# One normalisation of x instead of two, and a different split of the eight-bit feed-forward over the engines

### What does this kernel compute?

```python
def _layernorm(x, axis=-1, eps=1e-05):
    m = jnp.mean(x, axis=axis, keepdims=True)
    v = jnp.var(x, axis=axis, keepdims=True)
    return (x - m) / jnp.sqrt(v + eps)
...
    def act_quant_fake(x):
        scale = 127.0 / jnp.clip(jnp.max(jnp.abs(x), axis=-1, keepdims=True), 1e-05)
        return jnp.clip(jnp.round(x * scale), -128.0, 127.0) / scale
    def bitlinear(x, w, b):
        dqx = act_quant_fake(x)
        dqw = weight_quant_fake(w)
        return jnp.einsum('btd,hd->bth', dqx, dqw) + b
    h = layernorm(x, ln1_g, ln1_b)
    h = bitlinear(h, w1, b1)
    h = jax.nn.gelu(h, approximate=False)
    h = layernorm(h, ln2_g, ln2_b)
    h = bitlinear(h, w2, b2)
...
x = x + _L2_ffn_ref(_layernorm(x, axis=-1), ...)
```

### What does the change do?

The stage's x is normalised once: the variance v gives 1/sqrt(v(1+eps) + eps*eps) on GpSimd, which is the product of both deviations, and the first normalisation with its statistics goes. The clips of the rounded values go, on VectorE (x) and on GpSimd (hidden). Of the hidden layer's normalisation VectorE keeps the centring with the gain; ScalarE multiplies by the deviation, GpSimd adds the shift. The rounding of the hidden layer goes from VectorE to GpSimd. VectorE's order in the body changes: bias of the next hidden layer ahead of scale_x, the result of the previous batch behind it.

```diff
 def quantise_steps(dve, q, buf, source, p, n):
-    def rounding():
-        dve.wait_ge(level_done, n + 1)
-        for t in range(NT):
-            dve.tensor_scalar(source[:, t, :], source[:, t, :], buf.scale[:, t:t + 1], ROUND, ALU.mult, ALU.add
-                              ).then_inc(rounded, 1)
...
-            def clip_x(m, p):
-                dve.wait_ge(s.rounded_a, NT * (m + 1))
-                dve.tensor_scalar(g.xn[p][:, :, :], g.xn[p][:, :, :], *limits).then_inc(s.clipped_a, 1)
+            def round_x(m, p):
+                dve.wait_ge(s.level_a, m + 1)
+                for t in range(NT):
+                    dve.tensor_scalar(g.xn[p][:, t, :], g.xn[p][:, t, :], g.quant_a.scale[:, t:t + 1], ROUND,
+                                      ALU.mult, ALU.add).then_inc(s.rounded_a, 1)
...
-            def normalise_hidden(n, p):
+            def centre_hidden(n, p):
...
-                dve.wait_ge(s.rstd_h, n + 1)
-                dve.wait_ge(s.gain_h, NT * (n + 1))
-                for t in range(NT):
-                    h = hid[p][:, t, :]
-                    dve.scalar_tensor_tensor(out=h, in0=h, scalar=g.rstdh[:, t:t + 1], in1=cfg.shift2,
-                                             op0=ALU.mult, op1=ALU.add).then_inc(s.shift_h, 1)
...
             def body(n, p):
...
                 gather_hidden(n, p)
                 gather_x()
-                normalise_hidden(n, p)
-                apply_x()
-                gather_x2()
+                centre_hidden(n, p)
+                centre_x()
+                if has(n, 1):
+                    bias(n + 1, 1 - p)
+                scale_x()
                 if has(n, -1):
                     final(n - 1, 1 - p)
-                if has(n, 1):
-                    bias(n + 1, 1 - p)
+                peak_x()
                 dve.wait_ge(s.shift_h, NT * (n + 1))
-                for step in (peak_h, centre_x, guard_h, scale_x, reciprocal_h, peak_x, level_h, guard_x, round_h,
-                             reciprocal_x, level_x, round_x):
+                for step in (peak_h, guard_x, guard_h, reciprocal_x, reciprocal_h, level_x, level_h):
                     step()
-                if has(n, 2):
-                    clip_x(n + 2, p)
+                if nxx:
+                    round_x(n + 2, p)
...
         @block.gpsimd
...
+                for t in range(NT):
+                    pool.wait_ge(s.scaled_h, NT * n + t + 1)
+                    pool.tensor_tensor(out=hid[p][:, t, :], in0=hid[p][:, t, :], in1=cfg.shift2,
+                                       op=ALU.add).then_inc(s.shift_h, 1)
                 if has(n, 2):
-                    front_pool(pool, s, g, cfg, n + 2)
-
-                wait_apart(pool, s.rounded_b, NT * (n + 1))
-                pool.tensor_scalar(hid[p], hid[p], *limits).then_inc(s.clipped_b, 1)
+                    ln_pool(pool, s, g, 0, n + 2, twice=True)
+                wait_apart(pool, s.level_b, n + 1)
+                for t in range(NT):
+                    pool.tensor_scalar(hid[p][:, t, :], hid[p][:, t, :], g.quant_b.scale[:, t:t + 1], ROUND,
+                                       ALU.mult, ALU.add).then_inc(s.rounded_b, 1)
...
         @block.scalar
...
+            def scale_hidden(n, p):
+                act.wait_ge(s.rstd_h, n + 1)
+                for t in range(NT):
+                    act.wait_ge(s.gain_h, NT * n + t + 1)
+                    act.activation(hid[p][:, t, :], hid[p][:, t, :], ACT.Copy, scale=g.rstdh[:, t:t + 1]
+                                   ).then_inc(s.scaled_h, 1)
...
             def body(n, p):
+                scale_hidden(n, p)
                 if has(n, 1):
                     gelu(n + 1, 1 - p)
-                act.wait_ge(s.clipped_b, n + 1)
+                act.wait_ge(s.rounded_b, NT * (n + 1))
                 act.activation(ints_b, hid[p], ACT.Identity, bias=g.minus_round[:, :]).then_inc(s.low_b, 1)
```

More of the change, by code:

```diff
@@ L2545, in quantise_steps @@
 def quantise_steps(dve, q, buf, source, p, n):
-    peak_done, guard_done, recip_done, level_done, rounded = q
+    peak_done, guard_done, recip_done, level_done = q
     def peak():
@@ L2565, in level @@
                           ).then_inc(level_done, 1)
-    def rounding():
-        dve.wait_ge(level_done, n + 1)
-        for t in range(NT):
-            dve.tensor_scalar(source[:, t, :], source[:, t, :], buf.scale[:, t:t + 1], ROUND, ALU.mult, ALU.add
-                              ).then_inc(rounded, 1)
-    return peak, guard, reciprocal, level, rounding
+    return peak, guard, reciprocal, level
 def quantised_feed_forward(nc, g, name, cfg):
@@ L2585, in quantised_feed_forward @@
     with ExitStack() as ctx:
-        s = sem_space(nc, ctx, name, LN_SEMS + " low_a at_full at_ready hidden_full biased geled clipped_a clipped_b "
-                      "stats_h mean_h veps_h rstd_h gain_h shift_h low_b bt_full bt_ready out_full "
+        s = sem_space(nc, ctx, name, LN_SEMS + " low_a at_full at_ready hidden_full biased geled "
+                      "stats_h mean_h veps_h rstd_h gain_h scaled_h shift_h low_b bt_full bt_ready out_full "
                       "residual_added target_ready " + " ".join(f"{x}_{k}" for k in "ab" for x in Q.split()))
-        qa = (s.peak_a, s.guard_a, s.recip_a, s.level_a, s.rounded_a)
-        qb = (s.peak_b, s.guard_b, s.recip_b, s.level_b, s.rounded_b)
+        qa = (s.peak_a, s.guard_a, s.recip_a, s.level_a)
+        qb = (s.peak_b, s.guard_b, s.recip_b, s.level_b)
         sb, two = scratch(nc, ctx)
@@ L2596, in quantised_feed_forward @@
         AT, HB, BT, OUT = g.bank[0], g.bank[1:5], g.bank[5], g.bank[6:8]
-        limits = (ROUND + 127.0, ROUND - 128.0, ALU.min, ALU.max)
         block = ctx.enter_context(nc.Block())
@@ L2651, in prologue @@
                         step()
-                    clip_x(m, m)
+                    round_x(m, m)
                 bias(0, 0)
             def body(n, p):
-                steps = ln_steps(dve, s, g, cfg, n + 2, p) if has(n, 2) else [lambda: None] * 5
-                gather_x, apply_x, gather_x2, centre_x, scale_x = steps
+                nxx = has(n, 2)
+                steps = ln_steps(dve, s, g, cfg, n + 2, p) if nxx else [lambda: None] * 3
+                gather_x, centre_x, scale_x = steps
+                peak_h, guard_h, reciprocal_h, level_h = quantise_steps(dve, qb, g.quant_b, hid[p], p, n)
+                peak_x, guard_x, reciprocal_x, level_x = quantise_x(n + 2, p) if nxx else [lambda: None] * 4
                 gather_hidden(n, p)
                 gather_x()
-                normalise_hidden(n, p)
-                apply_x()
-                gather_x2()
+                centre_hidden(n, p)
[3 more added lines that the diff above has]
+                scale_x()
                 if has(n, -1):
                     final(n - 1, 1 - p)
-                if has(n, 1):
-                    bias(n + 1, 1 - p)
-                peak_h, guard_h, reciprocal_h, level_h, round_h = quantise_steps(dve, qb, g.quant_b, hid[p], p, n)
-                peak_x, guard_x, reciprocal_x, level_x, round_x = (quantise_x(n + 2, p) if has(n, 2)
-                                                                   else [lambda: None] * 5)
+                peak_x()
                 dve.wait_ge(s.shift_h, NT * (n + 1))
-                for step in (peak_h, centre_x, guard_h, scale_x, reciprocal_h, peak_x, level_h, guard_x, round_h,
-                             reciprocal_x, level_x, round_x):
+                for step in (peak_h, guard_x, guard_h, reciprocal_x, reciprocal_h, level_x, level_h):
                     step()
-                if has(n, 2):
-                    clip_x(n + 2, p)
+                if nxx:
+                    round_x(n + 2, p)
             per_batch(dve, prologue, body, lambda: final(B - 1, 1))
@@ L2695, in body @@
                                    op=ALU.add).then_inc(s.residual_added, 1)
-            per_batch(pool, lambda: (front_pool(pool, s, g, cfg, 0), front_pool(pool, s, g, cfg, 1)), body)
+            per_batch(pool, lambda: [ln_pool(pool, s, g, 0, m, twice=True) for m in range(2)], body)
         @block.scalar
@@ L2701, in integers_x @@
             def integers_x(m, p):
-                act.wait_ge(s.clipped_a, m + 1)
+                act.wait_ge(s.rounded_a, NT * (m + 1))
                 act.activation(ints_a, g.xn[p][:, :, :], ACT.Identity, bias=g.minus_round[:, :]).then_inc(s.low_a, 1)
@@ L3185, in build @@
         quantised_feed_forward(nc, g, "net4", record(
-            source=g.X, residual=g.X, target=g.X, norms=[(None, None, None), (row("L2_ffn_ln1_g"), row("L2_ffn_ln1_b"), None)],
+            source=g.X, residual=g.X, target=g.X, norms=[(row("L2_ffn_ln1_g"), row("L2_ffn_ln1_b"), None)],
             w1=w1q, b1=row("L2_ffn_b1"), gain2=row("L2_ffn_ln2_g"), shift2=row("L2_ffn_ln2_b"), w2=w2q,
```

### What did one profiled run look like?

One profiled execution on the slowest core, in us unless ns is written; L12 is line 12 of the kernel. 1 busy time (PEld: TensorE's weight loads), 2 busy tenths in 40 slices (PEclk: granted clock), 3 DMA queues, 4 the chain that ended last, 5 costly groups with the idle time before them and its releaser, 6 DMA issues. The chain is left out here.

```text
span 2775.0 us, 53058 instructions
## 1 busy us (share of the span) xinstructions
PE 1989.3 (72%) x17181; PEld 1294.4 (47%) x17188; DVE 1756.9 (63%) x4496; ACT 923.7 (33%) x1929; POOL 987.9 (36%) x1765
## 2 busy tenths in 40 slices
PE   3888867649996777777638898888675112499956
PEld 1555544446664444444327566676443111267632
DVE  2666657654444565555413799737676999678759
ACT  0333333222221444444414344440232222255421
POOL 3343321110000677777734344463110233244320
PEclk8999978859997899999869799999787555599959
DMA  3000000000000001100100000000000000000000
GB/s 121 1 0 0 1 1 1 1 0 0 0 0 27 9 17 18 19 17 16 18 15 0 11 1 0 1 0 30 1 0 1 0 0 0 1 1 0 0 3 28
DMA packets 21387, 25.16 MB, mean 9 GB/s; under 512 B 3168, under 2 KB 17184, under 8 KB 21152
## 3 DMA queue, kind: packets, MB, share of 16 engines
q1 hardware_dynamic: 21280, 23.79, 3.6%
HBM read 13.04 MB, written 2.10 MB: 5 GB/s over the span
## 5 line engine op out<-in xcount | busy, mean ns | idle before, releaser
L977 DVE TENSOR_REDUCE negmax<-bank 128x2 f32<-128x512 f32 x256 | 164.5, 685 | 102.7 <-PE bank L1204 102.4
L1913 POOL TENSOR_TENSOR E<-E,recips 128x512 f32<-128x512 f32 x128 | 133.8, 1045 | 239.9 <-DVE recips L1872 239.8
L1065 POOL TENSOR_TENSOR prob<-prob 128x256 f32<-128x256 f32 x256 | 192.6, 783 | 0.0
L160 POOL TENSOR_SCALAR veps<-mv 128x2 f32<-128x2 f32 x192 | 43.8, 228 | 403.4 <-DVE mv L191 400.9
L1125 ACT ACTIVATE prob<-bank 128x512 f32<-128x512 f32 x256 | 132.2, 603 | 134.7 <-PE bank L1227 134.7
L378 POOL TENSOR_SCALAR_AFFINE_SELECT prob<-prob 128x256 f32<-128x256 f32 x256 | 99.8, 406 | 205.8 <-ACT prob L419 205.7
L306 DVE TENSOR_REDUCE negmax<-bank 128x2 f32<-128x512 f32 (+1 forms) x192 | 123.7, 687 | 74.3 <-PE bank L480 74.3
L2056 PE MATMUL bank<-KX,xT 128*128 128x512 f32 x256 | 145.8, 654 | 21.4 <-ACT KX L1967 17.7
L162 POOL TENSOR_TENSOR rstd<-veps,minus_half 128x2 f32<-128x2 f32 x208 | 153.2, 736 | 17.4
L419 ACT ACTIVATE prob<-bank 128x384 f32<-128x384 f32 x256 | 106.3, 497 | 142.3 <-PE bank L506 142.3
L2757 PE MATMUL bank<-identh,ints_b 128*128 128x128 bf16 x128 | 16.5, 311 | 177.1 <-ACT ints_b L2723 177.1
(11 more groups left out here) (347 smaller groups left out, 5385.5 us busy)
## 6 DMA issues: line engine op xcount, KB each, us to landing
shared<-recips SPq DMA_DIRECT2D x64, 128.0 KB
out_x<-X SPq DMA_DIRECT2D x16, 128.0 KB, 1.8
row_tile<-in_rows SPq DMA_DIRECT2D x1, 1792.0 KB, 13.9
weights_first<-in_L_w SPq DMA_DIRECT2D x3, 512.0 KB, 5.7
sums<-Oraw SPq DMA_DIRECT2D x64, 4.0 KB
ctxT<-in_ctxT SPq DMA_DIRECT2D x2, 256.0 KB, 9.6
weights_first<-in_L_w SPq DMA_DIRECT2D x2, 256.0 KB, 5.0
weights_second<-in_L_w SPq DMA_DIRECT2D x2, 256.0 KB, 2.9
```

Source lines behind the costliest of these rows:

```text
L977: dve.tensor_reduce(negmax[:, qt, :].rearrange("p (g j) -> p g j", g=G)[:, g0:g0 + 2, 2 * jp + odd], two_groups(bank), AX_X, ALU.max, nega ...
L1065: pool.tensor_tensor(out=exps[:, 0:T], in0=exps[:, 0:T], in1=exps[:, T:2 * T], op=ALU.add).then_inc(s.summed, 1)
L1913: pool.tensor_tensor(out=by_head(E[u]), in0=by_head(E[u]), in1=recips[u][:, :].unsqueeze(2).to_broadcast([P, HU, TC]), op=ALU.mult).then_i ...
```

### How long did it take before?

| what | value |
|---|---|
| time, median of 3 runs (lowest to highest) | 2772.84 us (2771.44 to 2779.13) |
| profiled execution: time / span | 2777.05 / 2775.0 us |
| VectorE, TensorE, GpSimd, ScalarE busy over the span | 63%, 72%, 36%, 33% |
| loop of this stage, first ints_b to last (2170.3 to 2391.2 us) | 220.90 us |
| busy in it: VectorE / GpSimd / ScalarE / TensorE | 205.94 / 71.77 / 58.34 / 44.60 us |
| granted TensorE clock in it | 0.50 |
| per body on VectorE: second statistics of x / their aggregation / clip of x | 0.49 / 0.25 / 0.29 us |

### What happened to the run time?

The kernel now needs 1.2% less time.

The kernel after takes 2740.85 us (median of 4 runs, 2736.59 to 2745.91), the kernel before beside it 2774.49 us (2771.44 to 2779.13): 0.9878 of it, 95% interval 0.9851 to 0.9905, or 33.6 us less. The stage itself, from its first statistics of x to the end of its last result, went from 258.8 us (2137.53 to 2396.28) to 223.8 us (2133.21 to 2356.99). So this stage accounts for the measured difference: the profiled executions differ by 40.2 us (spans of 2775.0 and 2734.8 us), and the 5.2 us outside the stage lie in stages that the diff does not touch.

The account below looks back on a forecast made before the run. VectorE was taken to bound the stage before, a chain through four engines after: 2.5 us saved in each of fourteen bodies (35 us), plus 5 us prologue, minus 1 us at the end, 39 us; forecast 2734 us, range 2717 to 2751 us.

Parts of the forecast that it names:

- VectorE bounds the stage before: In the stage's loop VectorE is busy for 205.94 us of 220.90 us; a full body takes 15.63 us.
- 3.9 us per body leave VectorE: Per body, hidden scaling 1.41, rounding 0.88, first normalisation of x 0.60, statistics 0.49 + 0.25, clip 0.29 us leave VectorE.
- A ring through four engines binds after: Per body, GpSimd's rounding, ScalarE and TensorE, ScalarE's scaling, GpSimd's shift and deviation, then VectorE follow in turn: 13.1 us.
- 2.5 us saved per body: Each full body goes from 15.63 us to 13.1 us, saving 2.5 us and not 3.9 us.
- 39 us in all: Over the stage, fourteen bodies give 35 us, the prologue some 5 us, and the last two bodies give back about 1 us.
- The way to slower: GpSimd's additions beside VectorE's work take three times their price; body grows to 16.5 us, kernel near 2785 us; slower 0.03.

### Why was the prediction right, and where a term was off?

The kernel went from 2774.49 to 2740.85 us (-33.6 us), because VectorE, which set the pace of the stage, lost one of the two normalisations of x and the stalls and work of the two clips. That is shown by runs of these parts alone: from 15.36 us per body before, one normalisation alone gave 13.79 us (kernel 2749.35 us), and without the clips 12.31 us (kernel 2725.94 us). The other half of the change, the scaling on ScalarE with the shift and the rounding on GpSimd, gave part of this back: with both returned to VectorE the body took 11.98 us and the kernel 2720.51 us, against 13.30 us and 2740.85 us as changed.

- *VectorE bounds the stage before.* Right: in 199.63 us of full bodies it was busy for 188.12 us and waited for 1.3 us.
- *3.9 us per body leave VectorE.* Too small: its busy time fell by 5.2 us. The prediction counted the operations that go, and not the stalls that go with them: level_a took 1.04 us beside GpSimd's clip and 0.22 us without it, the two roundings of x 1.03 us beside GpSimd's addition of the residual and 0.47 us in the kernel after. Together 1.4 us, which is about the gap.
- *A ring through four engines binds after, with 13.1 us per body.* Right: 13.28 us from one ints_b to the next, each link starting as the one ahead ends. GpSimd's rounding took 1.65 us with its start (1.3 predicted), the way from ints_b to the next scaling 3.46 us (3.6), ScalarE's scaling up to the first addition 0.80 us (0.7), the two additions 2.49 us (2.2), the deviation of x with its start 1.1 us (1.2), VectorE's part from scale_x to the levels about 3.8 us (4.1). That the sum is within 0.2 us is in part luck: three links were 0.7 us too short together and the other three 0.5 us too long. The stalls that it left out of VectorE's sum are no link of the ring, so the sum of the ring held without them.
- *2.5 us saved per body.* This is the term that was mis-sized: it measured 2.05 us. The 15.63 us of before were read from a single body; bodies of before alternate between about 15.2 and 15.6 us, with a mean of 15.36 us. The other 0.2 us is the ring, 13.30 us on average instead of 13.1 us.
- *39 us in all: 35 from fourteen bodies, 5 from the prologue, 1 given back at the end.* Of the stage's 35.0 us the profile puts 26.7 us in thirteen intervals and 7.3 us ahead of the first ints_b (32.8 to 25.5 us, which holds the prologue and the first body; if that body saved 2.05 us like the others, an estimate, the prologue saved 5.3 us). The last two intervals gave 1.0 us (21.3 to 20.3 us) instead of losing it.
- *The way to slower, GpSimd's additions at three times their price.* It did not come: 1.26 us each, 1.75 times the 0.72 us of the 256-column addition. Nor does its sum come out: three times 2.2 us adds 4.4 us to the 13.1 us, which makes a body of 17.5 us and not of 16.5 us.

What the prediction did not see is that the moves are a loss. It knew that 1.4 us of the 3.9 us would not come back, but did not ask which part of the change causes the ring. With the scaling and the shift alone returned to VectorE the kernel took 2715.99 us, 25 us less than as changed. And GpSimd's order alone explains 1.31 us of the ring: with the deviation of x made ahead of the shift additions, no work moved, the body took 11.99 us (kernel 2731.42 us, with earlier stages slower in its profiled execution).

### What carries over to other kernels?

Work taken off the binding engine pays only until the next ring closes; before moving it, follow one tile around all in-order engines and add the links, above all those where an engine is busy with the previous tile when the moved work arrives. Split a change into what disappears and what only moves: here the former, with a new order, was worth 3.4 us per body and the latter cost 1.3 us. A short operation that takes several times its usual time points at another engine's operation that starts and ends with it, and removing that one frees time on an engine that it does not run on: here 0.82 us of VectorE per body for a clip on GpSimd.

### What did the runs show of the hardware?

VectorE and GpSimd held each other up in both directions. A two-column scaling of VectorE (level_a) took 1.04 us in the kernel before, where it began 0.02 us after GpSimd's clip of 1024 columns, and 0.22 us in the kernel after; the rounding of x took 1.03 us beside GpSimd's addition of the residual, and 0.47 us in the kernel after. From the kernel before:

```profile
2261.41 1.04 DVE L2564 TENSOR_SCALAR level_a<-peakc_a,levels 128x2 f32<-128x2 f32 x1
2262.48 1.03 DVE L2570 TENSOR_SCALAR xn<-xn,qscale_a 128x128 f32<-128x128 f32 x2
2262.51 0.73 POOL L2693 TENSOR_TENSOR resb<-X,row_tile 128x256 f32<-128x256 f32 x1
```

The other way round, GpSimd's deviation of the hidden tile in the kernel after took 1.27 us where it began 0.02 us after VectorE's centring. Where it began 0.02 us ahead of it, it took 0.71 us and the centring its usual 1.38 us, so there neither held the other up:

```profile
2252.97 1.38 DVE L2624 SCALAR_TENSOR_TENSOR hid<-hid,mvh,row_tile 128x512 f32<-128x512 f32 x2
2252.99 1.27 POOL L2674 TENSOR_TENSOR rstdh<-veps,minus_half 128x2 f32<-128x2 f32 x1
...
2266.27 0.71 POOL L2674 TENSOR_TENSOR rstdh<-veps,minus_half 128x2 f32<-128x2 f32 x1
2266.29 1.38 DVE L2624 SCALAR_TENSOR_TENSOR hid<-hid,mvh,row_tile 128x512 f32<-128x512 f32 x2
```

With the deviation of x made ahead of the shift additions, VectorE's scale_x, which reads two inputs from SBUF, took 0.97 us per pair beside GpSimd's addition, and 0.61 us in the kernel after. Other operations were not held up: the bias, which reads PSUM and one row from SBUF, took 1.41 us per pair beside GpSimd's additions and 1.40 us in the kernel before without them, and the statistics took 1.29 us beside GpSimd's rounding, as in the kernel before without it.

The Trainium skill (SBUF — State Buffer, "SBUF: two separate sides") states that VectorE and GpSimd share a pair of ports as "an exclusive lock, not a bandwidth split": whichever starts first holds it for its whole instruction, GpSimd with any operation, VectorE in its two-port modes or, against a GpSimd operation that reads SBUF, with two SBUF inputs. The trace agrees for level_a, which began 0.02 us after GpSimd's clip and ended 0.02 us after it. It agrees in part for the deviation of the hidden tile, which was held up when the centring came first; that the centring kept its 1.38 us when the deviation came first does not fit a lock for the whole instruction.
